# The seam between graph attention and mixture of experts, reordered

### What does this kernel compute?

```python
def _layernorm(x, eps=1e-5): return (x - mean(x)) / sqrt(var(x) + eps)

# x: 32 graphs x 512 nodes x 256, adj: 32 x 512 x 512
h = _layernorm(x)
v, q, k = relu(h @ Wv + bv), relu(h @ Wq + bq), relu(h @ Wk + bk)
att = softmax((q @ k.T) * adj - 9e15 * (1 - adj))
x = x + relu((att @ v) @ Wo + bo)

tokens = _layernorm(x)                        # 16384 tokens x 256
probs = softmax(tokens @ router_w.T)          # 8 experts
rw, re = top_k(probs, 2); rw = rw / max(sum(rw), 1e-12)
y = tokens
for e in range(8):
    y = y + combine[:, e:e + 1] * (gelu(tokens @ w1[e] + b1[e]) @ w2[e] + b2[e])
x = x + y
```

### What does the change do?

- The last graph's second normalisation moves from GpSimd to ScalarE, and TensorE transposes each tile as soon as it is there. ScalarE splits all its remaining expert matrices ahead of that. `rstd_plus` is made after `norm_bias`, in all graphs.
- On VectorE the last graph splits the transposed rows of graph 30 before its own projection, and takes the statistics in two parts.
- The last graph's ranks, gates and slots are interleaved with the first steps of the block table.
- At the start of the expert stage layer 1 and GELU of block 0 come before the transposes and the split of block 1.

```diff
                     if n == "2":
                         if not early(g, 1):
                             wait_apart(pool, base_ready, g)
-                        wait_apart(pool, root_step[n], 2 * g + 2)
-                        pool.tensor_scalar(rstd_plus[:], rstd[n][:], 1.0, 1.0, ALU.mult, ALU.add)
                     pool.wait_ge(root_step[n], 2 * g + 2)
                     pool.tensor_tensor(norm_bias[n][:], neg_mean[n][:], rstd[n][:], ALU.mult).then_inc(rstd_ready[n], 1)
+                    if n == "2":
+                        pool.tensor_scalar(rstd_plus[:], rstd[n][:], 1.0, 1.0, ALU.mult, ALU.add).then_inc(plus_ready, 1)
...
                 root("2", G - 1, xn2_ready)
-                apply2(G - 1, 1, G // 2 - 1)
                 write_ids(G - 1, 1, G // 2 - 1)
                 scatter(G - 2, 0)
+                pool.wait_ge(xn2_last, T)
                 scatter(G - 1, 1)
...
-                experts(range(EARLY_MATS, EARLY_MATS + 4))
+                experts(range(EARLY_MATS, 2 * E))
                 route_exp(G - 2)
-                experts(range(EARLY_MATS + 4, 2 * E))
+                act.wait_ge(rstd_ready["2"], G)
+                act.wait_ge(scattered[1], rows_of(1, G // 2 - 1))
+                for t in range(T):
+                    act.activation(rows[:, 1, t, 0:D], x1[:, 1, t, :], ACT.Identity, bias=norm_bias["2"][:, t:t + 1],
+                                   scale=rstd["2"][:, t:t + 1]).then_inc(xn2_last, 1)
                 route_in(G - 1)
...
+                    if last:
+                        for c in range(C):
+                            route_in(g - 1, c)
+                        projected(g, 0)
+                        residual(g, 1 - q, 0)
+                        dve.wait_ge(x1_ready, 2 * g + 1)
+                        for t in range(2):
+                            dve.bn_stats(st["2"][:, t, :], x1[:, 1 - q, t, :])
+                        projected(g, 1)
+                        residual(g, 1 - q, 1)
+                        stats2(g, 1 - q, range(2, T))
+                        route_choose(g - 1)
+                        return
...
-                experts(range(EARLY_MATS, EARLY_MATS + 2))
                 for c in range(C):
                     route_in(G - 1, c)
-                experts(range(EARLY_MATS + 2, EARLY_MATS + 4))
+                experts(range(EARLY_MATS, EARLY_MATS + 4))
                 route_choose(G - 1)
-                finish_routing(G - 1, 1)
...
+                dve.wait_ge(rank_psum, G)
+                dve.tensor_tensor(place[:], bank[2][:, 0:T * E].rearrange("p (t e) -> p t e", t=T),
+                                  carry[:].unsqueeze(1).to_broadcast([P, T, E]), ALU.add).then_inc(last_step, 1)
...
+                dve.scalar_tensor_tensor(table_i[:, 0, :], carry[:], float(BLOCK - 1), region_at[:], ALU.add,
+                                         ALU.subtract).then_inc(table_step, 1)
+                dve.wait_ge(expo_ready, G)
+                dve.tensor_reduce(gate_sum[:, 0, :], expo[:], AX.X, ALU.add)
...
-                route_in(G - 1, 1)
+                for t in range(T):
+                    pe.wait_ge(xn2_last, t + 1)
+                    for c in range(C):
+                        i = pe.transpose(bank[2 + c][:, t * P:(t + 1) * P], rows[:, 1, t, c * P:(c + 1) * P], ident[:])
+                        if t == T - 1:
+                            i.then_inc(xn2T_psum, 1)
...
                 x_hi(0, 0)
+                hidden(0, 0)
                 x_hi(1, 1)
-                hidden(0, 0)
...
                 x_lo(0, 0)
+                pick(0, 0, 0)
+                hidden_lo(0, 0)
                 x_lo(1, 1)
-                hidden_lo(0, 0)
-                pick(0, 0, 0)
...
                 turn_rows(0, 0, 0)
+                layer1(0, 0)
                 turn_rows(1, 1, 0)
-                layer1(0, 0)
```

More of the change, by code:

```diff
@@ L206, in build_program @@
             var_ready = {n: sem(f"var{n}_ready") for n in "12"}
+            plus_ready = sem("plus_ready")
             rstd_ready = {n: sem(f"rstd{n}_ready") for n in "12"}
@@ L275, in build_program @@
             rows_zeroed = sem("rows_zeroed")
+            xn2_last = sem("xn2_last")
+            last_step = sem("last_step")
             experts_hi = sem("experts_hi")
@@ L580, in base @@
                 def base(g, q):
-                    act.wait_ge(xn2_ready, g + 1)
+                    if isinstance(g, int) and g == G - 1:
+                        act.wait_ge(xn2_last, T)
+                    else:
+                        act.wait_ge(xn2_ready, g + 1)
+                    act.wait_ge(plus_ready, g + 1)
                     for t in range(T):
@@ L648, in lo_of, with norm_stats @@
                     return dve.tensor_tensor(dst, src, hi.bitcast(F32), ALU.subtract)
-                def norm_stats(n, src, g, first=False):
-                    for t in range(T):
+                def norm_stats(n, src, g, first=False, some=range(T)):
+                    for t in some:
                         i = dve.bn_stats(st[n][:, t, :], src[:, t, :])
@@ L663, in stats1, with stats2 @@
                     norm_stats("1", x_norm, g, first)
-                def stats2(g, q):
+                def stats2(g, q, some=range(T)):
                     dve.wait_ge(x1_ready, 2 * g + 2)
-                    norm_stats("2", x1[:, q], g, early(g, 1))
+                    norm_stats("2", x1[:, q], g, early(g, 1), some)
                 def xnT(g, c):
@@ L869, in graph @@
                     stats2(g, 1 - q)
-                    if last:
-                        route_choose(g - 1)
-                        return
                     qk(g + 1, 0)
@@ L970, in vector_attention @@
                 now, ago = slice(0, H), slice(H, BACK * H)
-                dve.wait_ge(ranks_read, G)
[L972 to L976, removed]
@@ L977, in vector_attention @@
-                then(dve.tensor_reduce(table[:, END, :], blocks_to, AX.X, ALU.add))
-                dve.scalar_tensor_tensor(table[:, START, :], table[:, END, :], -float(BLOCK), carry[:], ALU.mult, ALU.add)
-                then(dve.tensor_tensor(ended[:, :, 1:E + 1], over_experts(block_no[:], BACK * H),
-                                       over_blocks(table[:, END, :], BACK * H), ALU.is_ge))
+                dve.wait_ge(rank_psum, G)
+                dve.tensor_tensor(place[:], bank[2][:, 0:T * E].rearrange("p (t e) -> p t e", t=T),
+                                  carry[:].unsqueeze(1).to_broadcast([P, T, E]), ALU.add).then_inc(last_step, 1)
@@ new lines, in vector_attention @@
+                dve.wait_ge(last_step, 1)
+                dve.tensor_tensor(carry[:], carry[:], bank[2][:, T * E:(T + 1) * E], ALU.add).then_inc(ranks_read, 1)
+                for k in range(2):
+                    i = dve.tensor_tensor(place_top[:, k], place[:], is_top[:, k], ALU.mult)
+                i.then_inc(last_step, 1)
+                dve.wait_ge(ranks_read, G)
+                dve.scalar_tensor_tensor(table_i[:, 0, :], carry[:], float(BLOCK - 1), region_at[:], ALU.add,
+                                         ALU.subtract).then_inc(table_step, 1)
@@ new lines, in vector_attention @@
+                dve.wait_ge(expo_ready, G)
+                dve.tensor_reduce(gate_sum[:, 0, :], expo[:], AX.X, ALU.add)
+                dve.wait_ge(last_step, 2)
+                dve.tensor_reduce(slot_f[:], place_top[:], AX.X, ALU.add).then_inc(last_step, 1)
+                dve.wait_ge(table_step, 1)
+                dve.tensor_scalar(table_i[:, 1, :], table_i[:, 0, :], BLOCK.bit_length() - 1, None,
+                                  ALU.logical_shift_right).then_inc(table_step, 1)
+                dve.wait_ge(chosen_ready, G)
@@ new lines, in vector_attention @@
+                dve.tensor_tensor(gates[:], expo[:], chosen_bf[:, 0:T], ALU.mult).then_inc(last_step, 1)
+                dve.wait_ge(table_step, 2)
+                dve.tensor_copy(table[:, BLOCKS, :], table_i[:, 1, :]).then_inc(table_step, 1)
+                dve.wait_ge(last_step, 4)
+                dve.tensor_copy(slot[:, 1], slot_f[:]).then_inc(slots_ready, 1)
+                dve.tensor_reduce(gate_sum[:, 1, :], gates[:], AX.X, ALU.add).then_inc(last_step, 1)
+                dve.wait_ge(table_step, 3)
@@ new lines, in vector_attention @@
+                dve.tensor_tensor(blocks_to, not_after[:], table[:, BLOCKS, :].unsqueeze(1).to_broadcast([P, E, E]),
+                                  ALU.mult).then_inc(table_step, 1)
+                dve.wait_ge(last_step, 5)
+                dve.scalar_tensor_tensor(gate_sum[:, 2, :], gate_sum[:, 0, :], 1e-12, gate_sum[:, 1, :],
+                                         ALU.mult, ALU.max).then_inc(last_step, 1)
+                step[0] = 4
+                dve.wait_ge(table_step, 4)
+                dve.tensor_reduce(table[:, END, :], blocks_to, AX.X, ALU.add).then_inc(table_step, 1)
@@ new lines, in vector_attention @@
+                dve.wait_ge(last_step, 6)
```

(11 more changed lines are left out.)

### What does the profiler show before the change?

The page is one execution under the profiler, slowest core; times in us unless marked ns, Lnnn a source line. Parts: engine busy times, 40 slices in busy tenths (PEclk is TensorE's granted clock), DMA queues, the critical chain, the costliest instruction groups (busy, mean ns, idle before and its releaser), DMA issues. The chain is left out here.

```text
span 1465.9 us, 38263 instructions
## 1 busy us (share of the span) xinstructions
PE 1380.8 (94%) x9726; PEld 1250.6 (85%) x9727; DVE 1176.8 (80%) x3608; ACT 1035.8 (71%) x2130; POOL 951.9 (65%) x1079
## 2 busy tenths in 40 slices
PE   5999999999999999999999996599999999999992
PEld 4888888888888888988988885499999999999991
DVE  5889989989989988898898886577777767766661
ACT  4677777777777777777777675477777777777770
POOL 3435555555555555655655656588888888888886
PEclk9999999999999999999999998599999999999996
DMA  7634344344344344344434331498888888898875
GB/s 233 218 109 145 124 138 144 124 138 142 127 138 141 129 136 143 129 135 142 130 134 139 134 125 68 129 177 148 146 153 147 144 145 146 142 143 141 140 110 62
DMA packets 146290, 203.10 MB, mean 139 GB/s; under 512 B 14325, under 2 KB 103304, under 8 KB 146248
## 3 DMA queue, kind: packets, MB, share of 16 engines
q0 software_dynamic: 52560, 75.73, 29.0%
q1 hardware_dynamic: 93508, 126.77, 28.1%
q10 hardware_dynamic: 182, 0.15, 0.1%
HBM read 110.12 MB, written 92.48 MB: 138 GB/s over the span
## 5 line engine op out<-in xcount | busy, mean ns | idle before, releaser
L1305 POOL DMA_INDIRECT out_rows<-y,token x270 | 424.9, 1574 | 94.2 <-issue 46.5
L433 POOL DMA_INDIRECT rows_dram<-rows,slot x256 | 260.8, 1019 | 104.1 <-issue 103.8
L399 POOL TENSOR_SCALAR var_eps<-mv 128x4 f32<-128x4 f32 x64 | 12.5, 195 | 248.6 <-DVE x L902 150.2
L1440 PE MATMUL bank<-xT_hi,now 128*128 128x256 f32 x540 | 164.4, 304 | 0.0
L508 ACT ACTIVATE qk_hi<-bank,bias_qkv 128x512 fp32r<-128x512 f32 x128 | 88.1, 688 | 104.5 <-PE bank L1023 104.5
L1442 PE MATMUL bank<-xT_hi,now 128*128 128x256 f32 x540 | 152.8, 283 | 0.0
L1440 PE MATMUL bank<-w_hi,h_hi 128*128 x540 | 152.7, 283 | 0.0
L1441 PE MATMUL bank<-xT_lo,now 128*128 128x256 f32 x540 | 152.4, 282 | 0.0
L1441 PE MATMUL bank<-w_lo,h_hi 128*128 x540 | 152.4, 282 | 0.0
L1442 PE MATMUL bank<-w_hi,h_lo 128*128 x540 | 151.9, 281 | 0.0
L1021 PE MATMUL bank<-v_hi,w_hi 128*128 128x256 f32 x512 | 149.0, 291 | 0.0
(11 more groups left out here) (214 smaller groups left out, 4818.8 us busy)
## 6 DMA issues: line engine op xcount, KB each, us to landing
xrow<-rows_dram SPq DMA_DIRECT2D x135, 272.0 KB, 3.5
adj_t<-in_adj SPq DMA_DIRECT2D x32, 1024.0 KB, 5.9
x_norm<-in_x SPq DMA_DIRECT2D x32, 512.0 KB, 3.9
x_res<-in_x SPq DMA_DIRECT2D x32, 512.0 KB
out_rows<-x SPq DMA_DIRECT2D x32, 512.0 KB, 2.9
out_rows<-y,token POOLq DMA_INDIRECT x270
w_lo<-in_L_ffn_w SPq DMA_DIRECT2D x16, 256.0 KB, 5.9
rows_dram<-rows,slot POOLq DMA_INDIRECT x256, 2.4
```

The source lines that it names most:

```text
L433: pool.indirect_dma_start(rows_dram, bass.IndirectOffsetOnAxis(ap=slot[:, q, k, t:t + 1], axis=0), rows[:, q, t, :], None).then_inc(scatte ...
L1305: pool.indirect_dma_start(out, bass.IndirectOffsetOnAxis(ap=token[:, s, t:t + 1], axis=0), y[:, s, t, :], None, compute_op=ALU.add).then_i ...
L1440: pe.matmul(dst, a_hi, b_hi, start=start, stop=False)
```

### How fast was the old version?

| what | us |
| --- | --- |
| median of 3 runs (lowest, highest) | 1468.83 (1468.35, 1470.11) |
| the profiled execution, its span | 1467.6, 1465.9 |
| TensorE, VectorE, ScalarE, GpSimd busy | 1380.8, 1176.8, 1035.8, 951.9 |
| granted TensorE clock, 900 to 920, 920 to 940, 940 to 960 | 0.71, 0.50, 0.85 |
| last attention matmul of the last graph starts | 906.47 |
| first half of the projection of the last graph (VectorE) starts | 898.36 |
| statistics of the last graph: four tiles, start and duration | 908.60, 1.41 |
| the four ScalarE activations of the last `base`, start and duration | 923.88, 2.06 |
| rank matmuls of the last graph start | 925.29 |
| block 0: transposes start | 937.26 |

### Faster or slower?

The kernel needs nearly the same time, 0.24% less.

| | before | after |
| --- | --- | --- |
| median of 8 runs each (lowest, highest), us | 1467.2 (1464.9, 1470.11) | 1464.13 (1460.04, 1467.32) |
| ratio after to before, 95% interval | | 0.9976 (0.9965 to 0.9986) |
| the profiled execution, its span, us | 1467.6, 1465.9 | 1462.59, 1460.9 |

The change made the kernel faster by 0.24%: 3.5 us of 1467.2, with 2.1 to 5.1 by the interval. Single executions differ by more than that, much of it ahead of the seam: in the ten traces of this study GpSimd's root of graph 30 starts between 889.2 and 894.4 us.

The account below looks back on a forecast made before the run. The prediction took GpSimd's scatter-adds to set the expert stage's pace, the end moving with the first. Its terms, 2.4 + 0.2 + 2.3 + 0.4 - 0.9 = 4.4 us, gave 1464.4 us, 8 times in 10 within 1461.8 to 1467.2.

Parts of the forecast that it names:

- The end moves with the first scatter-add: Expert stage: GpSimd's 270 scatter-adds run nearly back to back to the end, so it moves with the first, at 950.71.
- VectorE's new order in the last graph: Attention tail: splitting before the projection ends the last attention matmul about 4 us earlier; GpSimd's root gains 2.4 us.
- The addition of one put behind the bias: GpSimd's normalisation steps in the attention tail: putting the addition behind the bias gains 0.2 us more.
- Normalisation on ScalarE instead of GpSimd: Last normalisation: ScalarE's 2.06 us replaces GpSimd's pass of 3.28, transposes following tile by tile; gain about 2.3 us.
- The table starting right behind the ranks: Block table: moved from behind the gates, it starts 1.1 us sooner, but interleaving stretches it; gain 0.4 us.
- The expert start: Layer 1 of block 0 waits 1.79 us less, but that of block 1 starts about 1.2 us later; loss 0.9 us.
- the slower case: Expert start: row loads no sooner, TensorE's lower clock kept for two blocks, 3 us lost, 1472 us; chance of slower 0.04.

### Why the prediction came out as it did

The measured time, 1464.13 us, is 0.3 us from the forecast of 1464.4, and the kernel is faster as forecast (ratio 0.9976, 0.9965 to 0.9986). The main cause is the shorter seam between the attention stage and the expert stage: from the normalisation root of the second last graph to the first scatter-add it takes 54.31 us instead of 59.74, and from there to the end GpSimd needs the same 515 us. That is 5.4 us in one trace of each: the root of the last graph comes 2.44 us earlier, the way from it to the second split of the transposed rows is 2.58 us shorter, the table up to block 0 brings 1.26, and the new expert start costs 0.85. The times show 3.5 us (2.1 to 5.1). The sum of the forecast, 4.4 us, lies between. That the time came so near is in part luck: the forecast took its 4.4 us off a median of 1468.83 us for the kernel before, which with more runs is 1467.2, and the sum holds terms that were too small and one that was too large. The terms do not add either: one swap of two small GpSimd instructions brings 4.3 of the 5.4 us when it is made alone, and 1.4 when all the rest is there already.

- The end moves with the first scatter-add: right. 515.19 us from there to the end before, 515.48 after.
- VectorE's new order in the last graph brings the last attention matmul about 4 us earlier, and GpSimd can use 2.4 of it: right in both sizes (the matmul starts at 902.02 instead of 906.47, the root of the last graph comes 2.44 us earlier), but not the only way there. With the two small GpSimd instructions in their old order VectorE's new order brought block 0 of the expert stage forward by 2.59 us. With them swapped it brought 1.20: when VectorE's old order alone was put back in the changed kernel, TensorE waited its 2.58 us for the split and yet kept the 2.4 GHz clock.
- "The addition of one put behind the bias gives 0.2 more": this step failed, as the forecast took the swap at its own length. Alone on the kernel before, this swap of two small GpSimd instructions brought block 0 forward by 3.60 us and the first scatter-add by 4.31 us. It gives graph 30's rows to TensorE 0.2 us sooner, which takes away a wait of 0.30 to 0.35 us that ended 2.5 us ahead of the longer wait of 2.58; with both waits the clock fell to 1.2 GHz for most of twelve attention matmuls (3 of 3 traces), with the longer and not the shorter it stayed (3 of 3), and so it did with the shorter and not the longer (one trace). And GpSimd's pass, which starts 0.27 us sooner behind its root, then escapes VectorE's matrix splits. In the changed kernel the swap shares the clock's part with VectorE's order: undone there it cost 0.45 us at block 0, and 1.43 at the first scatter-add, as layer 1 of block 1 then ran mostly at 1.2 GHz. The short wait stood in the timeline, and the forecast passed it by.
- Normalisation on ScalarE instead of GpSimd, 2.3 us: the size off, the stretch right. With the bias's 0.2 the forecast had 2.5 us from the root to the second split; measured 2.58 (9.18 to 6.60 us). But with GpSimd's pass put back alone the stretch grew by 1.26 us only. The 3.28 us of the pass before held one tile of 1585 ns among tiles of 555 to 592 ns, held up while VectorE split two expert matrices; where it meets no split the pass takes 2.18 to 2.21 us. With the swap of the two small instructions alone on the kernel before, the stretch was 7.83 us already. So half of the term is the engine, and most of the other half the meeting with VectorE's splits.
- The table starting right behind the ranks, 0.4 us after interleaving: sized too small. From the ranks' matmuls to its first step took 2.15 us before and 0.85 after. Its first seven steps took 1.40 us before and 1.61 after, so the stretch through interleaving was 0.2 us, not 0.7, and the term is 1.1 us (1.26 up to block 0).
- The expert start, a loss of 0.9 us: right. From block 0's transposes to the first scatter-add 14.30 us instead of 13.45, and with the old order put back alone 13.39. Layer 1 of block 1 started 1.6 us later, not 1.2, counted from block 0's transposes. In three other kernels with the new order the way to the first scatter-add took 15.28 to 15.53 us, as layer 1 of block 1 ran mostly at 1.2 GHz; the four with the old order took 12.74 to 13.71. So the slower case that the forecast named, the lower clock kept for two blocks at a cost of 3 us, came up in part, at about 2 us. Its other half did not: the row loads landed sooner, and block 0 started 6.28 us earlier.

What stays open: the times show about 2 us less than the two traces. The changed kernel without VectorE's order and the new normalisation shows the same gap, about 1.5 us by the times against 3.6 by its trace. Three things could explain it, and none was tested. The traced execution of the changed kernel was 1.5 us faster than its median. The expert start costs 2 us instead of 0.85 in some executions. And ahead of the seam, where counting from graph 30's root does not see it, TensorE's clock fell in four of the six traces with the swap and in none of the four without, at about 1.5 us a fall; with the swap alone the whole execution was 2.1 and 3.7 us shorter than two of the kernel before on the same chip, and with it undone in the changed kernel one execution took 1461.98 us, no more than the changed kernel's median. So the 4.3 us of the swap hold for the seam and are not shown for the whole time.

### What carries over to other kernels?

Price a small wait by what stands behind it, not by its own length: here TensorE waited 2.58 us soon after one of 0.3, and went on at the lower clock only in the traces with both. Two parts that remove the same loss do not add up, so undo each with and without the other. Count the whole execution too when an edit is made in every round of a loop: a gain at the end can be lost ahead of it. Before a slow pass is given to another engine, look at its single instructions: a longest far above the median points to a neighbour, and getting out of its way can bring as much. And a block started early gains nothing where the first output waits for the block behind it.

### What did the runs show of the hardware?

TensorE's granted clock fell in the last graph from 2.4 to 1.2 GHz behind an idle stretch of 2.58 us where another of 0.30 to 0.35 us had ended 2.5 us ahead of it (3 of 3 traces), and not where that one was missing (0 of 3); a wait of 0.65 us some 5 us ahead is in all six. Behind the fall attention matmuls started 0.21 us apart instead of 0.12. This is no rule for other places. Some 80 us earlier TensorE stood once for the rows of an earlier graph, with no wait in its rows since 39 us: behind 2.12, 2.21 and 2.35 us the clock fell, behind 1.16 to 2.15 us in the seven other traces it did not. And behind waits of 1.05 to 1.10 and 0.53 us near 37 us it fell in three of ten. So the length of the waits alone does not tell whether it falls, and what does stays open. The Trainium skill, page "TensorE: Matmul & The Clock Gate", section "What's actually happening", tells of a gate that passes half or all of the pulses, 1.2 or 2.4 GHz, and the traces agree: these matmuls take 0.41 or 0.28 us.

GpSimd's `tensor_scalar` on a tile in SBUF took 1585 ns instead of 555 to 592 while VectorE ran two `tensor_tensor` with both inputs in SBUF (1.29 us together); where the pass ended just before them, a cast of 0.18 us took 0.72. The Trainium skill, page "SBUF — State Buffer", section "Who interferes with whom", says that a VectorE instruction with two SBUF inputs contends with a GpSimd instruction that reads SBUF, and that the port pair which the two share is an exclusive lock. The traces agree: the long tile starts with the splits (915.1 against 915.08 us) and ends at 916.7, behind both.
